# Top-32 attention on one core: rows of 1024 scores searched in 22 chunks, not in 24

### What does this kernel compute?

```python
q = (query @ Wq.T + bq).reshape(Bn, Sq, H, DK).transpose(0, 2, 1, 3)   # 8 x 16 x 512 x 16
k = (key @ Wk.T + bk).reshape(Bn, -1, H, DK).transpose(0, 2, 1, 3)     # 8 x 16 x 1024 x 16
v = (value @ Wv.T + bv).reshape(Bn, -1, H, DK).transpose(0, 2, 1, 3)
scores = jnp.einsum('bhqd,bhkd->bhqk', q, k) / jnp.sqrt(DK)
scores = jnp.where(mask[:, None] == 0, NEG, scores)                    # the mask is all ones
vals, idx = jax.lax.top_k(scores, 32)
p = jax.nn.softmax(vals, axis=-1)
vg = jnp.take_along_axis(v[:, :, None, :, :], idx[..., None], axis=3)
ctx = jnp.einsum('bhqk,bhqkd->bhqd', p, vg)
x = x + jnp.tanh(g_xattn[0]) * (ctx.transpose(0, 2, 1, 3).reshape(Bn, Sq, Dm) @ Wo.T + bo)
x = x + jnp.tanh(g_ffn[0]) * experts(layernorm(x))                     # top 2 of 8 experts
```

### Which lines change?

One constant, the number of chunks, goes from 24 to 22. The chunks become 46 or 47 columns wide. The lists made of them shrink: 22 chunk maxima instead of 24, 44 instead of 48 for ranks 1 and 2, 66 instead of 72 for ranks 1 to 3 (74 instead of 80 with the 8 best of the rest), 110 instead of 120 for ranks 4 to 8.

```diff
@@ class Plan
-        self.CH = 24
+        self.CH = 22
         self.cut = [S2 * c // self.CH for c in range(self.CH + 1)]
         self.RA = 3
         self.NA = self.RA * self.CH
         self.NC = 8 + 8 * self.CH
```

### What did one profiled run look like?

One profiled execution on the slowest core, in us unless ns is written; L12 is line 12 of the kernel. 1 busy time (PEld: TensorE's weight loads), 2 busy tenths in 40 slices (PEclk: granted clock), 3 DMA queues, 4 the chain that ended last, 5 costly groups with the idle time before them and its releaser, 6 DMA issues. The chain is left out here.

```text
span 2929.6 us, 67782 instructions
## 1 busy us (share of the span) xinstructions
PE 2587.9 (88%) x18713; PEld 1622.1 (55%) x18713; DVE 2495.9 (85%) x18065; ACT 1823.7 (62%) x2372; POOL 1689.8 (58%) x3685
## 2 busy tenths in 40 slices
PE   7948999999999999999999999944728999999998
PEld 4613444444444444444444444423627999999998
DVE  6869999999999999999999999935737777777774
ACT  2228999999999999999999999931212222222221
POOL 2018888888888888888888888820450111121112
PEclk9969999999999999999999999975758999999999
DMA  6860112112112121121121211112432223222221
GB/s 201 263 165 15 51 38 65 29 38 65 29 45 58 29 60 43 29 65 38 29 65 38 45 49 38 29 32 62 131 110 81 58 71 71 71 57 60 60 41 18
DMA packets 110060, 186.11 MB, mean 64 GB/s; under 512 B 30064, under 2 KB 72304, under 8 KB 106608
## 3 DMA queue, kind: packets, MB, share of 16 engines
q1 hardware_dynamic: 90224, 150.28, 19.0%
q0 software_dynamic: 17920, 29.52, 4.8%
q10 hardware_dynamic: 1536, 1.99, 0.2%
HBM read 122.16 MB, written 61.64 MB: 63 GB/s over the span
## 5 line engine op out<-in xcount | busy, mean ns | idle before, releaser
L665 DVE MAX8 a_cand<-a_sc 128x8 f32<-128x43 f32 (+1 forms) x12288 | 1561.9, 195 | 23.9 <-ACT a_sc L604 23.9
L615 ACT ACTIVATE a_pT<-a_ps_e 128x1024 f32<-128x1024 f32 x512 | 522.8, 1021 | 136.1 <-PE a_ps_e L525 133.0
L604 ACT COPY a_sc<-a_ps_s 128x1024 f32<-128x1024 f32 x512 | 519.9, 1015 | 37.9 <-PE a_ps_s L504 35.2
L1616 POOL DMA_INDIRECT out<-e_y,e_xin x80 | 123.9, 1549 | 609.2 <-ACT e_y L1741 564.7
L597 ACT ACTIVATE a_side<-a_sc,a_next_under 128x1024 bf16<-128x1024 f32 x384 | 446.3, 1162 | 26.7 <-POOL a_next_under L773 26.7
L521 PE MATMUL a_ps_e<-a_floor,a_onesb 128*128 128x384 bf16 x1024 | 338.5, 331 | 98.5 <-ACT a_pT L615 97.8
L523 PE MATMUL a_ps_e<-a_big,a_side 128*128 128x128 bf16 x4096 | 395.2, 219 | 0.0
L525 PE MATMUL a_ps_e<-a_qs,a_ks 99*128 99x512 bf16 x1024 | 390.8, 382 | 0.0
L523 PEld LDWEIGHTS a_ps_e<-a_big,a_side 128*128 128x128 bf16 x4096 | 314.3, 97 | 130.0 <-issue 0.6
L1673 PE MATMUL e_ps_gu<-e_xh,e_wl 128*128 128x256 f32 x1280 | 362.0, 283 | 5.1 <-DVE e_xl L1752 5.1
L749 POOL TENSOR_SCALAR a_side<-a_sc,a_top 128x1024 bf16<-128x1024 f32 x128 | 366.0, 2859 | 0.0
(11 more groups left out here) (231 smaller groups left out, 5045.1 us busy)
## 6 DMA issues: line engine op xcount, KB each, us to landing
a_mask<-in_mask SPq DMA_DIRECT2D x32, 512.0 KB, 6.0
a_ks<-scr_k SPq DMA_DIRECT2D x32, 384.0 KB, 4.6
a_qs<-scr_q SPq DMA_DIRECT2D x192, 64.0 KB, 5.2
scr_disp<-a_blank SPq DMA_DIRECT2D x16, 650.0 KB, 7.5
e_xin<-scr_disp SPq DMA_DIRECT2D x40, 260.0 KB, 2.8
a_vs<-scr_v SPq DMA_DIRECT2D x32, 272.0 KB, 5.1
p_ctxT<-in_ctxT POOLq DMA_DIRECT2D x8, 1024.0 KB, 9.6
a_ks<-scr_k SPq DMA_DIRECT2D x32, 256.0 KB, 5.4
```

Source lines behind the costliest of these rows:

```text
L604: nc.scalar.copy(sc[:, T % SCORES, :], ps_s[:]).then_inc(copied, 1)
L615: nc.scalar.activation(pT[:, 2 * n:2 * n + 2, :].rearrange("p k q -> p (k q)"), ps_e[:], ACT.Exp).then_inc(expd, 1)
L665: ins = nc.vector.max(c[:, 8 + n:8 + n + 7 * CH + 1:CH], sc[:, T % SCORES, pl.cut[n]:pl.cut[n + 1]])
```

### What were the times without the change?

| | |
|---|---|
| median of 3 runs | 2930.17 us (2928.93 to 2932.66) |
| profiled execution | 2931.32 us, span 2929.6 us |
| PE busy | 2587.9 us (88%) |
| DVE busy | 2495.9 us (85%), 18065 instructions |
| ACT busy | 1823.7 us (62%) |
| POOL busy | 1689.8 us (58%) |

### What was expected?

It took a ring of TensorE and ScalarE, not VectorE alone, to bound the attention. 2930.2 less 19 us of waits plus 32 us of repair gave 2943, or 2927 with four passes; it took 2940 us, range 2890 to 2975.

### Did it help?

The edit cost 0.77% of the run time.

| | before | after |
|---|---|---|
| median | 2929.55 us (4 runs) | 2952.01 us (2951.51 to 2952.42, 4 runs) |
| ratio | | 1.0077, 95% interval 1.0062 to 1.0092 |
| span of the profiled execution | 2929.6 us | 2950.0 us |
| VectorE busy | 2495.9 us | 2467.8 us |

VectorE works less and the kernel takes longer. The next lines are of the page of the kernel after: the busy tenths, then groups of part 5 (busy us, mean ns of one, idle before and its releaser).

The account below looks back on a forecast made before the run.

Parts of the forecast that it names:

- both parts: Whole kernel: attention gains about 19 us from returned waits; the repair's added passes cost about 32 us.
- VectorE is never idle in the attention, yet isn't the only bound: Attention: VectorE's MAX8s show no wait, but TensorE and ScalarE form another bound, so its saving won't all come back.
- VectorE's own relief: Attention: two chunks fewer and shorter lists take 0.15 to 0.19 us from each of 512 tiles, 80 to 100 us.
- 60 to 82 ns of a MAX8 as fixed: Attention's chunk searches: of 127 ns per chunk of 43 columns, 60 to 82 ns do not depend on columns.
- a ring of 13.07 us a head: Attention: chain of ScalarE's and TensorE's work from exponential to exponential, without VectorE, 13.07 us against a mean of 13.3.
- ScalarE's waits for thresholds: Attention: ScalarE waits 17.7 us in 1600 for GpSimd's thresholds; only these come back, about 19 us over 128 heads.
- the mask's sign: Attention, ScalarE: once in four heads it makes the chain of TensorE and ScalarE longer still; no size given.
- Five repair passes instead of three: Repair: rows flagged about twice as often by binomial estimate, so five passes; four or seven nearly as likely.
- 15.8 us a pass: Repair: three passes, two steps apart from 1969.5 to 2001.1 us, 15.8 us each; two more add 32 us.
- The sum: Whole kernel: 2930.2 - 19 + 32 = 2943 us, with four passes 2927; 2940 us taken.

### Why was the prediction right, and what it sized wrongly?

The main cause of the result: the repair makes as many passes as there are tiles with a wrong threshold in the quarter of rows that has most of them. With 22 chunks these are five instead of three, and the two added passes cost 35.7 us, while the attention gives back only about 14. With 22 chunks and the repair held at three passes, which leaves tiles unrepaired, the kernel took 2912.67 us, 16.5 us less than before; with 24 chunks and the repair held to at least five passes it took 2964.1 us, 34.9 us more. The forecast of 2940 us (2890 to 2975, slower at 0.47) had both parts and the right side; 2952 us came out.

- **VectorE is never idle in the attention, yet isn't the only bound.** Right. Two chunks fewer took 57.0 us out of VectorE's busy time at equal passes (2495.9 to 2438.9 us), but only 13.6 us out of the attention. With 20 chunks VectorE was busy 560.81 of 600 us instead of 584.99, and the flags were counted only 0.3 us earlier.
- **VectorE's own relief, the work that the change takes off it, 80 to 100 us.** Mis-sized: its busy time fell by 57.0 us, of which the searches of the chunks are 43 (1561.9 to 1518.9 us) and the shorter lists the rest, about the 15 us forecast for them. The forecast took 60 to 82 ns of a MAX8 as fixed. In the kernel before, a run of six MAX8s on 42 or 43 columns starting at 1200.47 us took 0.72 us, so one follows the other after (0.72 - 0.196) / 5 = 0.105 us, of which about 45 ns are columns; the fixed part is 60 ns, and the 82 ns at the upper end came from busy time over count. After the change five on 46 or 47 columns took 0.63 us, 0.108 us each. 24 x 105 - 22 x 108 is 144 ns a tile, or 74 us over 512 tiles; why busy time shows only 43 of them wasn't resolved. A part may be that MAX8s ahead of a wait no longer overlap a successor. The size had no bearing on the time, as another bound came first. The Trainium skill, "Vector Engine (DVE) Microarchitecture Reference", section "5.2 Measured stream behaviour on trn2", gives built-in one- and two-source operations about 75 ns per instruction after queue overlap, plus 1.04 ns per column. The slope agrees with the short lists here (25 ns for 24 columns); the fixed cost of this case's MAX8 is nearer 60 ns.
- **TensorE and ScalarE wait for each other in a ring of 13.07 us a head, so only ScalarE's waits for thresholds, 19 us, can be won.** The mechanism was right, the size somewhat high: 13.6 us in the attention. ScalarE's threshold waits fell by 20.3 us (26.7 to 6.4), but its idle time ahead of the exponential, for TensorE, grew by 9.9 (136.1 to 146.0). The forecast named the mask's sign, once in four heads, as making the ring longer and gave it no term. The ring is shown by one edit made twice: the mask's sign cut from 1024 to 64 columns gave nothing with 24 chunks (ratio 0.9999) and 17 us with 22 chunks and three passes. In that last kernel the attention took 1672.9 us, 13.1 us a head, the length forecast for the ring without the sign; with the full sign it took 1691.5 us, 13.2 us a head.
- **Five repair passes instead of three, estimated from how often a row overflows its candidate lists.** Right, though the forecast called four or seven nearly as likely, so the exact five was partly luck. The number follows the width of the chunks: 3, 5 and 11 passes for 24, 22 and 20 chunks, the order that an estimate of how often a chunk holds more than 8 of a row's top 32 gives. All three are from one set of inputs. Which of the two ways of overflowing raised a flag (over 8 in one chunk, or over 8 of lower rank in all) wasn't tried and stays open.
- **15.8 us a pass, so 32 us for two more.** This is the step that failed. It divided the time from the first to the last start of the repair's search by two steps that aren't alike. The three searches of the kernel before, in VectorE's timeline:

```profile
1969.45 1.23 DVE L1157 MAX8 g_top<-g_s 128x8 f32<-128x1024 f32 x1 [0.24 <-DVE g_s L1154]
...
1983.22 1.23 DVE L1157 MAX8 g_top<-g_s 128x8 f32<-128x1024 f32 x1 [0.24 <-DVE g_s L1154]
...
2001.14 1.23 DVE L1157 MAX8 g_top<-g_s 128x8 f32<-128x1024 f32 x1 [0.24 <-DVE g_s L1154]
```

The first step is 13.8 us, the second 17.9, and an added pass is one of the second kind. So two passes cost 36 us and not 32 (35.7 us in the kernel after). GpSimd's timeline of the kernel after (start, duration, instruction, idle before) suggests why later steps are longer; these lines are of its fourth pass:

```profile
1996.50 0.19 POOL L989 COPY attn<-g_fixed 32x16 f32 x1 [13.41 <-issue]
1997.27 1.28 POOL L989 COPY attn<-g_fixed 32x16 f32 x2 [0.58 <-issue]
1999.07 0.19 POOL L989 COPY attn<-g_fixed 32x16 f32 x1 [0.51 <-issue]
1999.94 0.95 POOL L984 MEMSET g_s<- 128x1024 f32 x1 [0.68 <-remote]
```

and VectorE in the same pass:

```profile
2001.13 1.29 DVE L1154 COPY_PREDICATED g_s<-g_mask,g_ps_s 128x1024 f32<-128x1024 int32 x1 [2.87 <-remote]
```

From the third pass on GpSimd first puts the tile before in place (here 1996.50 to 1999.26) and only then clears the score buffer, for which VectorE waits 2.87 us; in the second pass VectorE waited 0.55 us, for TensorE. That is 2.3 us of the 4. VectorE itself also has more to do in these passes: in the last round of its search it divides the tile before by its sums,

```profile
1994.11 0.17 DVE L1175 RECIPROCAL g_rden<-g_ps_o 128x1 f32<-128x1 f32 x1 [0.18 <-remote]
1994.41 0.97 DVE L1178 TENSOR_SCALAR g_fixed<-g_ps_o,g_rden 32x16 f32<-32x16 f32 x4
```

which takes it about 1.6 us, from 1993.92 to 1995.52 with the gaps, and which the step from the first to the second search doesn't hold. The order of this work wasn't changed in a run, so the reason is read from the trace alone.

- **The sum.** 19 us less and 32 us more gave 2943 us, moved toward the 2927 us of four passes to 2940. With the measured sizes of the two terms the same sum is 2930.2 - 13.6 + 35.7 = 2952.3 us, where 2952.01 us was measured, so these two sizes account for the miss. For the spans, where the earlier start and the rest of the program count too: 2929.6 - 16.5 + 35.7 + 1.2 = 2950.0 us, the span after.

### What carries over to other kernels?

A parameter that makes the fast path cheaper may make its exceptions more frequent. Where a repair or fallback stage exists, count its passes in the trace, ask how the change moves that count with the data, and price an added pass by the steady distance between two late ones, not by the mean. An engine at 100% busy may stand only a per cent ahead of another bound: look for the chain of waits that doesn't pass through it, and take that chain's length as the least time that relieving the engine can leave.

### What did the runs show of the hardware that was not expected?

The longer repair also showed in TensorE's granted clock, with no cost that can be seen. From the page of the kernel with 20 chunks:

```profile
PE   7949999999999999999999999243553999999998
...
PEclk9969999999999999999999999555666999999999
```

Where TensorE was busy two to five tenths of a slice, during repair and routing, the granted clock stood at 0.5 to 0.6 of full speed, near the lower level of 1.2 GHz, and once the experts' matmuls kept TensorE busy for nine tenths or more of a slice it was back at 0.9 or more, toward 2.4 GHz. Routing and experts took no longer for it: from routing's first MAX8 of the expert scores to the end of the span passed 2929.6 - 2059.2 = 870.4 us before, 2950.0 - 2079.9 = 870.1 us after and 3059.9 - 2190.0 = 869.9 us with 20 chunks.
